# Values of a chunk projected in its own slot, staged requests for the first weights, rows of x on GpSimd's queue

**Trace summary.** The page is one execution under the profiler, slowest core; times in us unless marked ns, Lnnn a source line. Parts: engine busy times, 40 slices in busy tenths (PEclk is TensorE's granted clock), DMA queues, the critical chain, the costliest instruction groups (busy, mean ns, idle before and its releaser), DMA issues.

```text
span 1437.2 us, 25333 instructions; the slowest of 8 cores (1427.6 to 1437.2 us)
## 1 busy us (share of the span) xinstructions
PE 1366.6 (95%) x8960; PEld 688.7 (48%) x8960; DVE 549.3 (38%) x960; ACT 388.3 (27%) x734; POOL 303.8 (21%) x481
## 2 busy tenths in 40 slices
PE   6669998999999999999999999999999999999996
PEld 4446665556644444444444444444444444444442
DVE  2547887788886222213112222221222222122122
ACT  2335565556663111111111111111111111111111
POOL 3226665666668100001000000100000000000000
PEclk9979999999999999999999999999999999999998
DMA  9977679877888912002001200300120030010011
GB/s 145 140 136 155 143 168 142 180 145 157 172 185 161 172 45 72 0 16 83 20 1 60 59 1 18 88 12 1 59 60 0 23 96 0 1 59 30 0 37 52
DMA packets 145897, 111.27 MB, mean 77 GB/s; under 512 B 109168, under 2 KB 109168, under 8 KB 145776
## 3 DMA queue, kind: packets, MB, share of 16 engines
q1 hardware_dynamic: 127776, 76.08, 20.9%
q0 software_dynamic: 18000, 33.56, 15.6%
HBM read 100.69 MB, written 33.55 MB: 93 GB/s over the span
## 4 chain that ended last, share of the span: by engine, by line
PE 86%; DVE 4%; SPq 3%; DMA 3%; issue 3%; ACT 1%; POOL 1%; DVEq 0%; POOLq 0%; ACTq 0%
PE S L434 23%; PE PR L390 22%; PE PR L403 22%; PE S L372 7%; PE PR L283 5%; SPq L807 2%; PE PR L274 2%; PE PR L295 1%; PE S L356 1%; PE PR L303 1%; DMA wupk<-wupk 1%; PE S L338 1%; SPq L819 1%; DVE Sc L609 1%; DVE st L655 1%
## 5 line engine op out<-in xcount | busy, mean ns | idle before, releaser
L403 PE MATMUL PR<-x1Tb,wu 128*128 128x512 bf16 x1536 | 362.9, 379 | 0.0
L390 PE MATMUL PR<-x1Tb,wg 128*128 128x512 bf16 x1536 | 362.9, 379 | 0.0
L434 PE MATMUL S<-wdn,h 128*128 128x512 bf16 x1536 | 332.8, 379 | 0.0
L682 DVE TENSOR_TENSOR h<-PR,sil 128x512 bf16<-128x512 f32 x192 | 132.8, 692 | 499.3 <-PE PR L403 499.2
L534 ACT ACTIVATE sil<-PR 128x512 bf16<-128x512 f32 x192 | 114.6, 597 | 571.8 <-PE PR L390 571.7
L434 PEld LDWEIGHTS S<-wdn,h 128*128 128x128 bf16 x1536 | 150.3, 98 | 181.2
L390 PEld LDWEIGHTS PR<-x1Tb,wg 128*128 128x128 bf16 x1536 | 150.2, 98 | 180.9
L403 PEld LDWEIGHTS PR<-x1Tb,wu 128*128 128x128 bf16 x1536 | 150.1, 98 | 181.0
L1025 POOL TENSOR_TENSOR vep<-mv,bias_sb 128x1 f32<-128x1 f32 x32 | 6.1, 189 | 912.8 <-DVE mv L793 912.8
L781 DVE SCALAR_TENSOR_TENSOR r<-S,x1k 128x512 f32<-128x512 f32 x64 | 44.3, 692 | 231.1 <-PE S L434 231.1
L283 PE MATMUL PR<-xT,wq 128*64 128x256 bf16 x2048 | 122.5, 275 | 0.4 <-issue 0.3
(11 more groups left out here) (58 smaller groups left out, 728.7 us busy)
## 6 DMA issues: line engine op xcount, KB each, us to landing
xk<-x SPq DMA_DIRECT2D x32, 512.0 KB, 5.0
y<-r SPq DMA_DIRECT2D x32, 512.0 KB, 2.7
xT<-xt POOLq DMA_DIRECT2D x32, 256.0 KB, 7.3
V<-v_s SPq DMA_DIRECT2D x32, 256.0 KB, 4.0
x_s<-x SPq DMA_DIRECT2D x32, 256.0 KB, 5.3
x1k<-x_s SPq DMA_DIRECT2D x32, 256.0 KB, 2.6
v_s<-vtok SPq DMA_DIRECT2D x240, 32.0 KB, 3.1
wg<-wg POOLq DMA_DIRECT2D x24, 256.0 KB, 5.9
```

Of the source, the lines that this page charges most:

```text
L390: mm = pe.matmul(PR[2 * n % 4][:, :], wg[:, m * 1024 + j * 128:m * 1024 + (j + 1) * 128], x[:, j * 512:(j + 1) * 512], start=(j == 0), sto ...
L403: mm = pe.matmul(PR[(2 * n + 1) % 4][:, :], wu[:, m * 1024 + j * 128:m * 1024 + (j + 1) * 128], x[:, j * 512:(j + 1) * 512], start=(j == 0 ...
L434: mm = pe.matmul(DB[n % 4], h[:, o:o + 128], wdn[:, k * 1024 + hf * 512:k * 1024 + (hf + 1) * 512], start=(j == 0), stop=(j == MT - 1))
L682: ve.tensor_tensor(h[:, o:o + 512], PR[(2 * n + 1) % 4][:, :], sil[n % 2][:, :], ALU.mult).then_inc(v_h, 1)
```

**Timings so far.**

| | us |
|---|---|
| time, median of 3 runs | 1434.58 (1433.3 to 1435.49) |
| the profiled execution's own time | 1438.86 |
| its span on the slowest core | 1437.2 |
| TensorE's matmuls busy | 1366.6 (95%) |
| VectorE busy | 549.3 (38%) |
| ScalarE busy | 388.3 (27%) |
| GpSimd busy | 303.8 (21%) |
| matmuls of the gate, of the up and of the down product | 362.9, 362.9, 332.8 |

**Computes.**

```python
q = x @ Wq + bq                        # 1024 -> 1024
kv = (x @ Wdown + bdown) @ Wup + bup   # 1024 -> 256 -> 2048
q, k, v = heads(q), *split(heads(kv))  # 16 heads of 64; q and k rotated
att = softmax(einsum('bthd,btgd->bthg', q, k) / 8)
x = layernorm(x + einsum('bthg,btgd->bthd', att, v).reshape(B, T, D) @ Wout + bout)
h = silu(x @ wg.T / 127) * (x @ wu.T / 127)
y = layernorm(x + h @ wd.T / 127)
```

**Patch.** Three things. (1) The plan of projections: before, values of stage 0 are projected in slots 0 and 1, and values of the next stage within slots 0 to 3 already; after, values of chunk c are projected in slot c up to chunk 8, and slots 8, 12, 16 and 20 project those of one chunk more, so that the values of the last chunk are projected in slot 27, as before. The loads of `V` in SyncE's queue follow that order, and values of chunks 2 and 3 no longer borrow the buffers of x1. VectorE takes the maximum of the scores before the first eviction of a slot, not after it, and evicts k 4 of stages 1 on, in place of k 6. (2) At the start, GpSimd waits for earlier transfers to land before it asks for `wupk`, for pieces of `wq`, and for `bvt` and `wupv`. (3) The rows of x and `bout` are loaded by GpSimd's queue; pieces of `wg` are asked for one slot later.

```diff
+HALVES = [
+    (["lat0", "lat1"], ["q0", "v", "v"]),
+    (["q1", "q2"], ["v", "q3", "v"]),
+    (["q4", "k0", "k1"], ["v", "q5", "k2", "v", "k3"]),
+    (["q6", "k4", "k5"], ["k6", "q7", "k7", "v", "v"]),
+]
+HEADS = ["lat0", "lat1"] + [f"k{a}" for a in range(8)] + [f"q{a}" for a in range(8)]
+TWICE = (8, 12, 16, 20)
+VLAST = NCH - 1 - len(TWICE)
+VSLOT = sorted(list(range(VLAST + 1)) + list(TWICE))
 def slots():
     plan, n = {}, 0
     for i in range(-1, NCH):
+        chunks = [c for c in range(NCH) if VSLOT[c] == i]
         if i == -1:
+            first, then = HEADS, []
         elif i == 0:
+            first, then = ["v", "v", "lat0", "lat1"], ["q0"]
+        elif i <= VLAST:
+            first, then = HALVES[i % 4]
+        else:
+            first, then = [], []
+        if len(chunks) == 2:
+            then = then + ["v", "v"]
...
-    return (kind == "q" and a != 3) or (kind == "k" and a not in (3, 6))
+    return (kind == "q" and a != 3) or (kind == "k" and a not in (3, 4))
...
-                    for u in early[:1]:
-                        evict(*u)
-                    if i >= 0:
+                    if i < 0:
+                        for u in early:
+                            evict(*u)
+                    else:
                         largest(i)
-                    for u in early[1:]:
-                        evict(*u)
+                        for u in early:
+                            evict(*u)
...
                 for i in range(NCH + 4):                 # SyncE
-                    if i < NCH:
+                    if i == VSLOT[8] + 1:
+                        values_in(VSLOT[8])
+                    if VSLOT[8] < i < NCH:
                         values_in(i)
-                    if 0 <= i - 1 < NCH:
-                        c = i - 1
-                        if c >= 3:
-                            sp.wait_ge(g_x1, c - 2)
-                        sp.dma_start(xk[c % 3][:, :], x_d[c * 128:(c + 1) * 128, :]
-                                     ).then_inc(d_xk[c % 3], 16)
...
+                    if 0 < i <= VSLOT[8]:
+                        values_in(i - 1)
+                    if i < NCH:
                         values_out(i)
...
+                gp.wait_ge(d_wdl[1], 16)                 # GpSimd
                 gp.dma_start(wupk[:, :], wupk_d[:, :]).then_inc(d_wk, 16)
                 for m in range(8):
+                    if m == 0:
+                        gp.wait_ge(d_xp[2], 16)
+                    elif m == 2:
+                        gp.wait_ge(d_wk, 16)
+                    elif m >= 3:
+                        gp.wait_ge(d_wq[m - 3], 16)
                     gp.dma_start(wq[:, m * 1024:(m + 1) * 1024], wq_d[:, m * 1024:(m + 1) * 1024]
                                  ).then_inc(d_wq[m], 16)
+                gp.wait_ge(d_wq[5], 16)
                 gp.dma_start(bvt[:, :], bv_d[:, :]).then_inc(d_bv, 16)
                 gp.dma_start(wupv[:, :], wupv_d[:, :]).then_inc(d_wv, 16)
                 for k in range(4):
                     load_x(1, k)
+                gp.dma_start(bout[:, :], bout_d[:, :]).then_inc(d_bo, 16)
+                def load_rows(c):
+                    gp.dma_start(xk[c % 3][:, :], x_d[c * 128:(c + 1) * 128, :]
+                                 ).then_inc(d_xk[c % 3], 16)
...
                     subtract(i)
+                    if i >= 4:
+                        gp.wait_ge(g_x1, i - 3)
+                    if i >= 1:
+                        load_rows(i - 1)
                     if i >= 2:
                         add_bias(i - 2)
```

More of the change, by code:

```diff
@@ L48 @@
 HALVES = [
[6 rows of a table removed]
-]
-HEADS = ([("lat", 0, 0), ("lat", 1, 0)] + [("k", a, 0) for a in range(8)] +
-         [("q", a, 0) for a in range(8)])
-VALUES = [("v", a, b) for a in range(4) for b in range(2)]
+    (["lat0", "lat1"], ["q0", "v", "v"]),
+    (["q1", "q2"], ["v", "q3", "v"]),
+    (["q4", "k0", "k1"], ["v", "q5", "k2", "v", "k3"]),
+    (["q6", "k4", "k5"], ["k6", "q7", "k7", "v", "v"]),
+]
+HEADS = ["lat0", "lat1"] + [f"k{a}" for a in range(8)] + [f"q{a}" for a in range(8)]
+TWICE = (8, 12, 16, 20)
+VLAST = NCH - 1 - len(TWICE)
+VSLOT = sorted(list(range(VLAST + 1)) + list(TWICE))
 def slots():
@@ L66, in slots @@
     for i in range(-1, NCH):
-        st = i // 4 + 1
-        first, then = [], []
+        chunks = [c for c in range(NCH) if VSLOT[c] == i]
         if i == -1:
-            first = [(0,) + u for u in HEADS]
+            first, then = HEADS, []
         elif i == 0:
[L72 to L91, removed]
+            first, then = ["v", "v", "lat0", "lat1"], ["q0"]
[5 more added lines that the diff above has]
+            then = then + ["v", "v"]
+        values = iter([(c // 4, "v", c % 4, b) for c in chunks for b in range(2)])
+        both = []
+        for u in first + then:
+            if u == "v":
+                both.append((n,) + next(values))
+            else:
+                both.append((n, i // 4 + 1, u[:-1], int(u[-1]), 0))
+            n += 1
+        plan[i] = both[:len(first)], both[len(first):]
     return plan
@@ L209, in build_nc @@
         lat = [lat0, lat1]
-        def values_of(c):
-            return x1[c - 2] if c in (2, 3) else vtok[c % 2]
         bq, bk, bdl = bias[:, 0:16], bias[:, 16:32], bias[:, 32:34]
@@ L589, in evict @@
                             ve.wait_ge(d_bv, 16)
-                        if c >= 4 and b == 0:
+                        if c >= 2 and b == 0:
                             ve.wait_ge(d_vs[(c - 2) % 4], 128 * ((c - 2) // 4 + 1))
-                        ve.tensor_tensor(values_of(c)[:, b * 512:(b + 1) * 512], PR[n % 4][:, :],
+                        ve.tensor_tensor(vtok[c % 2][:, b * 512:(b + 1) * 512], PR[n % 4][:, :],
                                          bvt[:, b * 512:(b + 1) * 512], ALU.add
@@ L726, in _ @@
                         turn(i - 1, 3)
[L728 to L744, removed]
+                    for u in late[:1]:
+                        evict(*u)
+                    if i >= 3:
+                        spread(i - 3)
+                    for u in late[1:2]:
+                        evict(*u)
+                    if i >= 3:
+                        scale_of(i - 3)
+                    for u in late[2:]:
+                        evict(*u)
                     for n in last:
@@ L806, in values_out @@
                                 for t in range(2):
-                                    sp.dma_start(rows[b, t], values_of(c)[2 * b + t:128:8, :].rearrange(
+                                    sp.dma_start(rows[b, t], vtok[c % 2][2 * b + t:128:8, :].rearrange(
                                         "p (g d) -> p g d", d=64)).then_inc(d_vs[c % 4], 16)
@@ L821, in turn @@
                                      transpose=True).then_inc(d_x1T[st % 2], 16)
-                values_out(0)
-                sp.dma_start(bout[:, :], bout_d[:, :]).then_inc(d_bo, 16)
                 for i in range(NCH + 4):
-                    if i < NCH:
+                    if i == VSLOT[8] + 1:
+                        values_in(VSLOT[8])
+                    if VSLOT[8] < i < NCH:
                         values_in(i)
-                    if 0 <= i - 1 < NCH:
-                        c = i - 1
-                        if c >= 3:
-                            sp.wait_ge(g_x1, c - 2)
-                        sp.dma_start(xk[c % 3][:, :], x_d[c * 128:(c + 1) * 128, :]
-                                     ).then_inc(d_xk[c % 3], 16)
                     if 0 <= i - 4 < NCH:
@@ L838, in _ @@
                                      ).then_inc(d_x1[c % 2], 16)
-                    if 0 < i < NCH:
+                    if 0 < i <= VSLOT[8]:
+                        values_in(i - 1)
+                    if i < NCH:
                         values_out(i)
@@ L953, in normalise @@
                     gp.wait_ge(g_st, c + 1)
-                    if c < 2:
-                        gp.wait_ge(d_vs[c + 2], 128)
                     if c >= 2:
@@ L973, in _ @@
                         load_out(k)
-                    if 2 <= i < 26:
-                        m = i - 2
+                    if 3 <= i < 27:
+                        m = i - 3
                         gp.dma_start(wg[:, m * 1024:(m + 1) * 1024],
@@ L995, in _ @@
                 normalise(NCH - 4)
+                gp.wait_ge(g_x1, NCH - 3)
+                load_rows(NCH - 1)
                 add_bias(NCH - 2)
```

**Predicted.** On average TensorE was taken as the bound (95% busy), though waiting early in attention. Gains of 16.4, 5, 3 and 3.7 us made 28, less about 10: 1434.6 - 17 = 1417 us, range 1405 to 1429.

**After the run.** Slower: a run takes 1.3% more time than it did.

The changed kernel takes 1454.64 us, the median of 4 executions; one of them was disturbed, and without it the median is 1452.97 us (1449.16 to 1456.31), and here as below medians, ranges and ratios leave disturbed executions out. Against the kernel before the ratio is 1.013 (95% interval 1.0097 to 1.0163): slower by about 19 us, where 17 us less was forecast.

The account below looks back on a forecast made before the run.

Parts of the forecast that it names:

- The jam at the front: Early attention: most of TensorE's 16.4 us of waits, 8.5 for VectorE's emptying of PSUM and 7.9 for values, would go.
- the deduction of "about 10" us for late transfers: Early attention: about 10 us taken off the 28 us gain, for late weights and rows and no product saved.
- this way of ending slower: Slots 2 to 9: values made two slots before use, TensorE waits about 4 us per slot, 1442 us; slower 0.10.
- Taking x's rows off that queue: SyncE's queue in early attention: moving x's rows away would help relieve the jam; no separate size given.
- The start: Start of the kernel: fewer transfers at once would bring the first pieces of x some 3 us sooner.
- The clock: From 60 to 100 us: at full clock TensorE's 21.5 us of work would take 16.1 us, another 5 us gained.
- The wait of 3.7 us at 251 us: At 180 us and later: one 3.7 us wait, read as x's rows behind transposing transfers, should go.
- "No product is saved": Early attention: the change saves no product, one ground for taking about 10 us off the gain.

**Why the prediction was wrong.**

**The main cause.** Values of a chunk are now projected two slots before they are weighed, from chunk 9 on three and later more, and their way through HBM on SyncE's queue takes longer than that leaves: on the slowest core TensorE waits 25.6 us for `V` in the changed kernel (for chunks 1, 4, 8 and 13), 7.9 us before. With loads of `V` that take values stored two chunks earlier and so don't wait for their own, the other parts of the change kept, the kernel takes 1434.1 us instead of 1452.97, as long as the kernel before. With only the values of chunks 4 to 8 projected one slot sooner it takes 1443.51 us. The kernel before projects values, from chunk 4 on, four to six slots before they are weighed, and that lead hides the same way.

**The jam at the front.** I expected most of 16.4 us of waits at 64 to 91 us to go, 8.5 us for VectorE's emptying of a bank and 7.9 us for `V`. The first did go. For the new plan of projections by itself the front gained about what these waits came to: put alone into the kernel, it starts the scores of chunk 4 at 86.96 us, 16.7 us sooner than before, on core 0. In the whole change only 10.0 us are left there on that core and 5.8 us on core 7 (100.16 against 105.99 us), since the start comes later and a wait for values of chunk 1, 11.1 us on core 7, takes the place of the one for chunk 0.

**The step that failed** is the deduction of "about 10" us for late transfers, and with it the 7.9 us for `V` that I counted as gained. I charged late transfers once, at the front, for weights and rows. The cost comes again for values, whenever the way from PSUM back to `V` is longer than its slack, and the 7.9 us became 25.6. The rows for it were in the trace before the change: a store's last transfer had landed as late as 10.0 us after its issue, a load of `V` took 4.2 us in the median and up to 9.7, and eight stores took 5.1 us or more to issue. That is 5 + 10 + 10 = 25 us at worst, against two slots of 11.8 us each (four took 47.2 us), of which the time until the values leave PSUM goes off. I never made that sum. I did name this way of ending slower, values projected only two slots before their use, and gave it 1442 us and one chance in ten; it deserved more, with more than 4 us for its worst slot. One part of it was wrong: SyncE's queue shows no wait for normalised rows between 40 and 280 us of the changed kernel, it waits for values to leave PSUM and for stores to land. (The sum itself has a slip of 1 us, 28 less 10 is 18 and not 17, which changes nothing.)

**Sixteen stores in a row** I had missed. Slots that project the values of two chunks put sixteen stores ahead of the next loads in one queue, in order: 13.60 us of issuing ahead of a load that was wanted at its end. Taking x's rows off that queue, which I counted as relief, removes one issue per slot, about 0.4 us; the stores are eight, and take 5.1 us or more. With the rows on GpSimd's queue beside the new plan, and the old start, the ratio to the kernel before is 1.0063 (1.004 to 1.0087), with the plan alone 1.0052 (1.0035 to 1.0069). The Trainium skill, page "DMA: Bandwidth & Descriptors", section "Issuing engines are not separate DMA queues", says that transfers of all issuing engines end on the same 16 DMA engines and interleave. These runs agree in so far as they show no gain from the other queue; the interleaving itself they don't show.

**The start.** I expected the first pieces of x some 3 us sooner. They came 0.7 us sooner (the first matmul at 9.23 us, 9.95 before), the scores of chunk 0 at 39.55 instead of 40.07 us. The sign is the other way right after: xT of stage 1, now asked for behind weights that wait for one another, comes late, and the latents of stage 1 start at 50.75 us instead of 45.47. Beside the old plan of projections this costs nothing that can be measured: with the staged start and the rows on GpSimd's queue alone the ratio to the kernel before is 1.0004 (0.999 to 1.0018), and the scores of chunk 4 start at 106.75 us on core 7, 105.99 before, as the jam behind the start takes up the delay. Beside the new plan it is on the path: with the old start put back, the ratio to the kernel before falls from 1.013 (1.0097 to 1.0163) to 1.0063 (1.004 to 1.0087). It makes the loss larger; without most of the waits for `V` the kernel with the staged start is no slower than the one before.

**The clock.** I counted 5 us for the clock staying at full speed. It does from 60 to 80 us, 1.00 against 0.83. But it is 0.74 instead of 0.91 from 40 to 60 us, where the waits of the start stand, 0.66 as before from 80 to 100 us, with the wait of 11.1 us, and with the next waits 0.83 from 120 to 140 us and 0.91 from 180 to 220 us, where the kernel before had 1.00. (From 220 to 260 us both have 0.91.) After the first long wait sixteen matmuls take 5.96 us, 3.56 us at full clock.

**The wait of 3.7 us at 251 us** for ScalarE, which I read as x's rows late behind the transposing transfers, does go with the rows on another queue, and with them put back on SyncE's it is there again, 2.2 us on the slowest core. But the transposing transfers also delay the load of `V`: 2.55 us of wait beside the old plan once the rows are gone, 4.87 us beside the new one. Beside the new plan that isn't for the rows alone: with them back on SyncE's queue both waits stand there, 4.5 us for `V` and 2.2 us for ScalarE, on the slowest core.

**"No product is saved"**, one ground of that deduction, left out that products were moved from a place where they are free. The old plan projects values of eight chunks in slots 0 to 3, where TensorE waits anyway; the new one puts those of four of them into slots 8, 12, 16 and 20, where it is busy. Slots 16 to 19 and 20 to 23, without any wait for `V`, take 48.6 us on core 0 instead of 47.5 and 47.3. For the four such slots that makes about 5 us, an estimate from these rows.

What stays open: with older values in `V` the kernel is still not faster than before. Of 14.9 us that it loses between chunks 4 and 28, on core 0, slots 12 to 15 with the wait behind the transposing transfers make 10.7, and the moved products would account for nearly all the rest; taking that wait away was not tried. Nor is it shown how the start's delay of 4 us at chunk 1 becomes 7 to 9 us in the time of the slowest core (5 to 6 us in the mean of all cores). VectorE's new order was in every kernel with the new plan and was not tried apart.

**What to carry to other kernels.**

Before moving a producer closer to its consumer, write down the whole way between them in rows, with the slowest landing and not the median: the issue of all stores, the last one's landing, what else stands ahead of the load in its queue, the load. Lead time that looks wasteful may be what hides that way, and work done ahead while the engine waits at the front is free there and isn't later. A delay that a jam swallows today can be paid once a change removes the jam, so try the parts of a change alone and together.

**What the runs showed of the hardware.**

Eight small stores of one chunk's values, issued at 66.5 to 74.1 us, landed as late as 12.59 us after the last issue began, with the DMA engines busy for 0.93 of the time from 60 to 80 us; in the same kernel the shortest landing of such a store was 1.9 us and the median 3.3. I had not expected a factor of over six between the same transfers. The Trainium skill, page "DMA: Bandwidth & Descriptors", section "Anatomy of one DMA — SWDGE (gpsimd) path", puts the fixed part of a transfer at about 2 us, for GpSimd's path; the shortest landing here, on SyncE's queue, is near that, and what the rest of the 12.59 us was spent on these runs don't show.
